# Probabilities times values in three passes over rounded parts, with half of the normalisations on ScalarE, in the first stage of a two-stage attention kernel

**Profiler page.** How to read it: one execution, slowest core, us unless ns; L and a number is a source line. 1 busy time by engine, 2 the same in 40 slices (tenths; PEclk the granted TensorE clock), 3 DMA queues, 4 the chain that set the end, 5 groups by cost and what they waited for, 6 DMA issues and landing times. The chain is left out here.

```text
span 5143.3 us, 131687 instructions
## 1 busy us (share of the span) xinstructions
PE 4691.1 (91%) x46304; PEld 3458.3 (67%) x46304; DVE 4340.6 (84%) x9857; ACT 3513.8 (68%) x11106; POOL 2698.4 (52%) x2522
## 2 busy tenths in 40 slices
PE   7999999997999999999999999999999999999996
PEld 4666666665677676766767667676766767676675
DVE  7888888887888888888888888888888888888886
ACT  3444444446777777777777777777777777777774
POOL 5555555555555555555555555555555555555552
PEclk9999999999999999999999999999999999999998
DMA  1000000002111121111211111111111111111111
GB/s 47 3 3 3 3 3 1 3 3 56 43 43 43 43 54 40 45 45 40 54 44 43 45 43 42 52 44 42 45 43 51 43 43 45 40 50 45 41 43 52
DMA packets 106090, 188.92 MB, mean 37 GB/s; under 512 B 20064, under 2 KB 26976, under 8 KB 105056
## 3 DMA queue, kind: packets, MB, share of 16 engines
q1 hardware_dynamic: 105440, 180.50, 13.3%
HBM read 25.23 MB, written 4.19 MB: 6 GB/s over the span
## 5 line engine op out<-in xcount | busy, mean ns | idle before, releaser
L1058 ACT ACTIVATE pr<-SB,nms,inv 128x96 f32<-128x96 f32 x3072 | 1280.7, 426 | 380.3 <-DVE nms L1228 376.9
L739 POOL TENSOR_TENSOR pr<-pr,rs 128x384 f32<-128x384 f32 x768 | 634.9, 827 | 1643.8 <-DVE rs L1237 1643.8
L723 POOL TENSOR_TENSOR rot<-rot,t 128x512 f32<-128x512 f32 x768 | 1031.3, 1343 | 5.2 <-DVE t L1149 5.2
L1024 ACT ACTIVATE sq<-Q 128x512 f32<-128x512 f32 x768 | 459.2, 598 | 483.0 <-PE Q L791 465.9
L789 PE MATMUL Q<-whi,xs_hi 128*128 128x512 f32 x1152 | 544.9, 473 | 190.6 <-DVE kT L1166 186.4
L1058 ACT ACTIVATION_READ_ACCUMULATOR pr<-SB,nms,inv 128x1 f32 x3072 | 610.7, 199 | 0.0
L1221 DVE TENSOR_REDUCE SB<-SB 128x4 f32<-128x384 f32 x768 | 432.1, 563 | 189.7 <-PE SB L819 182.3
L1147 DVE TENSOR_TENSOR rot<-Q,tab 128x512 f32<-128x512 f32 x768 | 531.0, 691 | 5.8 <-ACT sq L1024 4.6
L833 PE MATMUL OB<-prT,v 96*64 96x64 f32 x12288 | 527.3, 228 | 0.6 <-issue 0.6
L350 PE MATMUL OB<-probsT,vg 128*128 128x512 f32 x1024 | 525.8, 596 | 0.0
L1149 DVE TENSOR_TENSOR t<-Q,tab 128x512 f32<-128x512 f32 x768 | 522.4, 680 | 0.0
(11 more groups left out here) (147 smaller groups left out, 10207.4 us busy)
## 6 DMA issues: line engine op xcount, KB each, us to landing
v<-vt SPq DMA_DIRECT2D x384, 192.0 KB, 2.6
v<-vt SPq DMA_DIRECT2D x384, 128.0 KB, 2.4
v<-vt SPq DMA_DIRECT2D x288, 64.0 KB, 1.9
stage<-in_next SPq DMA_DIRECT2D x47, 224.0 KB, 3.0
v<-vz SPq DMA_DIRECT2D x96, 64.0 KB, 1.9
fw<-in_fw SPq DMA_DIRECT2D x6, 537.0 KB, 3.9
wo<-in_wo SPq DMA_DIRECT2D x6, 512.0 KB, 4.5
x_scratch<-x1s SPq DMA_DIRECT2D x8, 256.0 KB, 2.0
```

The costliest lines, as they stand in the source:

```text
L723: pool.tensor_tensor(rot[:, c, :], rot[:, c, :], t2[:, c % 2, :], ALU.add).then_inc(S["rot0"], 1)
L739: pool.tensor_tensor(pr[:, k % 2, :, :], pr[:, k % 2, :, :], rs[:, k % 2, :].unsqueeze(2).to_broadcast([P, 4, KEYS]), ALU.mult).then_inc(S ...
L1024: nc.scalar.activation(sq[:, c % 2, :], UNIT[c][:, :], ACT.Square).then_inc(S["sq"], 1)
L1058: nc.scalar.activation(pr[:, k % 2, unit, :], SH[:, h, j * KEYS:(j + 1) * KEYS], ACT.Exp, bias=nms[:, k % 2, unit:unit + 1], scale=inv[:, ...
```

**Starting point.**

| | before |
|---|---|
| time, median of 3 runs | 5147.69 us (5147.48 to 5149.05) |
| profiled execution: its time, its span | 5145.12 us, 5143.3 us |
| busy share of the span: PE, DVE, ACT, POOL | 91%, 84%, 68%, 52% |
| busy share from 300 to 900 us (first stage): PE, DVE, ACT, POOL | 96%, 84%, 48%, 54% |
| TensorE clock granted in that stretch | 0.98 to 1.00 of full speed |

**Computes.**

```python
def _L0_attn_ref(x, Wqkv, bqkv, Wpre, Wpost, Wout, bout):
    ...
    q = apply_rope(q)
    k = apply_rope(k)
    logits = jnp.einsum('bhid,bhjd->bhij', q, k) * SCALE
    logits = jnp.einsum('bhij,gh->bgij', logits, Wpre)
    attn = jax.nn.softmax(logits, axis=-1)
    attn = jnp.einsum('bhij,gh->bgij', attn, Wpost)
    out = jnp.einsum('bhij,bhjd->bhid', attn, v)
    out = out.transpose(0, 2, 1, 3).reshape(b, n, DIM)
    return out @ Wout.T + bout
...
x = x + _layernorm(_L0_attn_ref(_layernorm(x, axis=-1), ...), axis=-1)
x = x + _layernorm(_L0_ffn_ref(_layernorm(x, axis=-1), ...), axis=-1)
```

**Change tried.**

- The weighted values and the transposed probabilities are kept as a rounded part (`hi`, float32r) and a remainder (`lo`). The product becomes three passes, hi x hi, hi x lo and lo x hi, in place of one in float32.
- ScalarE copies every transposed tile out of PSUM as the high part; VectorE then makes the low part, the tile in PSUM minus the high part. Before, each of them copied every second tile.
- GpSimd writes the weighted values in float32 (`vgf`), ScalarE rounds them (one copy a head), GpSimd subtracts.
- The division by the row sums stays on VectorE for even tiles; for odd ones it is an activation on ScalarE.
- Two buffers of the second stage are allocated in that stage's scope.

```diff
 # GpSimd
+                    def weigh_v(b, g):
...
+                        pool.tensor_tensor(
+                            vgf[:, g % 2, :, :].rearrange("p t (h e) -> p t h e", e=A_HD),
+                            vA[:, bass.ds(TILES * (b % 2), TILES), :].rearrange("p t (h e) -> p t h e", e=A_HD),
+                            w, ALU.mult).then_inc(s_vgf, 4)
+
+                    def low_v(b, g):
+                        base = 64 * b
+                        at_least(pool, s_vgh, base + 4 * g + 4)
+                        pool.tensor_tensor(vg[1][:, g % 2, :, :], vgf[:, g % 2, :, :], vg[0][:, g % 2, :, :],
+                                           ALU.subtract).then_inc(s_vg, 4)
...
                         for g in range(A_HEADS):
+                            weigh_v(b, g)
                             if g < A_HEADS - 2:
                                 weigh_q(b, g + 2)
...
-                            at_least(pool, s_av, base + 4 * (g - 1))
-                            w = wpost[:, g:g + 1, :].unsqueeze(3).to_broadcast([P, TILES, A_HEADS, A_HD])
-                            pool.tensor_tensor(
-                                vg[:, g % 2, :, :].rearrange("p t (h e) -> p t h e", e=A_HD),
...
+                            low_v(b, g)
 # TensorE, step s
                             f = s - 3
...
-                                pe.wait_ge(s_pn, base + f + 1)
-
-                                if f % 2 == 0:
-                                    at_least(pe, s_pe_dve, base + f)
-                                else:
-                                    at_least(pe, s_pe_act, base + f - 1)
+                                if f % 2:
+                                    pe.wait_ge(s_pn_act, base + f + 1)
+                                else:
+                                    pe.wait_ge(s_pn_dve, base + f + 2)
+                                at_least(pe, s_pt_lo, base + f - 1)
...
-                                pe.matmul(OB[:, :], vg[:, h % 2, j, :], probsT[:, h % 2, j, :],
-                                          start=(h == 0 and j == 0),
+                                pe.matmul(OB[:, :], vg[0][:, h % 2, j, :], probsT[0][:, h % 2, j, :],
+                                          start=(h == 0 and j == 0), stop=False)
+                                pe.matmul(OB[:, :], vg[0][:, h % 2, j, :], probsT[1][:, h % 2, j, :],
+                                          start=False, stop=False)
+                                pe.matmul(OB[:, :], vg[1][:, h % 2, j, :], probsT[0][:, h % 2, j, :], start=False,
                                           stop=(h == -1 and j == TILES - 1)).then_inc(s_av, 1)
 # ScalarE, step s
                             f = s - 4
-                            if f % 2 == 1 and not (first and f < 0) and not (tail and f >= 0):
+                            if not (first and f < 0) and not (tail and f >= 0):
                                 g, i = divmod(f, TILES)
                                 act.wait_ge(s_pt, base + f + 1)
                                 at_least(act, s_av, base + 4 * (g - 1))
-                                nc.scalar.copy(probsT[:, g % 2, :, i * P:(i + 1) * P],
-                                               TBK[1][:, :].rearrange("p (j q) -> p j q", j=TILES)
-                                               ).then_inc(s_pe_act, 2)
+                                nc.scalar.copy(probsT[0][:, g % 2, :, i * P:(i + 1) * P],
+                                               TBK[f % 2][:, :].rearrange("p (j q) -> p j q", j=TILES)
+                                               ).then_inc(s_pt_hi, 1)
                             if not tail:
                                 act.wait_ge(s_nm, base + s + 1)
                                 at_least(act, s_pt, base + s - 3)
                                 nc.scalar.activation(probs[:, s % 4, :], LB[s % 4][:, :], ACT.Exp,
...
+                            f = s - 2
+                            if f % 2 and not (first and f < 0) and not (tail and f >= 0):
+                                act.wait_ge(s_rc, base + f + 1)
+                                nc.scalar.activation(probs[:, f % 4, :], probs[:, f % 4, :], ACT.Copy,
+                                                     scale=rsum[:, f % 4:f % 4 + 1]).then_inc(s_pn_act, 2)
+                            g, i = divmod(s, TILES)
+                            if i == 2 and not tail:
+                                act.wait_ge(s_vgf, base + 4 * g + 4)
+                                at_least(act, s_av, base + 4 * (g - 1))
+                                nc.scalar.copy(vg[0][:, g % 2, :, :], vgf[:, g % 2, :, :]).then_inc(s_vgh, 4)
 # VectorE, step s
                             f = s - 4
-                            if f % 2 == 0 and not (first and f < 0) and not (tail and f >= 0):
+                            if not (first and f < 0) and not (tail and f >= 0):
                                 h, r = divmod(f, TILES)
-                                dve.wait_ge(s_pt, base + f + 1)
-                                at_least(dve, s_av, base + 4 * (h - 1))
-                                dve.tensor_copy(probsT[:, h % 2, :, r * P:(r + 1) * P],
-                                                TBK[0][:, :].rearrange("p (j q) -> p j q", j=TILES)
-                                                ).then_inc(s_pe_dve, 2)
+                                dve.wait_ge(s_pt_hi, base + f + 1)
+                                dve.tensor_tensor(probsT[1][:, h % 2, :, r * P:(r + 1) * P],
+                                                  TBK[f % 2][:, :].rearrange("p (j q) -> p j q", j=TILES),
+                                                  probsT[0][:, h % 2, :, r * P:(r + 1) * P],
+                                                  ALU.subtract).then_inc(s_pt_lo, 1)
                             f = s - 2
                             if not (first and f < 0) and not (tail and f >= 0):
                                 dve.wait_ge(s_exp, base + f + 1)
                                 dve.reciprocal(rsum[:, f % 4:f % 4 + 1], sums[:, f % 4:f % 4 + 1]).then_inc(s_rc, 1)
-                                dve.wait_ge(s_rc, base + f + 1)
-                                dve.tensor_scalar(probs[:, f % 4, :], probs[:, f % 4, :], rsum[:, f % 4:f % 4 + 1],
-                                                  None, ALU.mult).then_inc(s_pn, 1)
+                                if f % 2 == 0:
+                                    dve.wait_ge(s_rc, base + f + 1)
+                                    dve.tensor_scalar(probs[:, f % 4, :], probs[:, f % 4, :],
+                                                      rsum[:, f % 4:f % 4 + 1], None, ALU.mult).then_inc(s_pn_dve, 2)
                             if not tail:
                                 dve.wait_ge(s_lg, base + s + 1)
                                 dve.tensor_reduce(nmx[:, i:i + 1], LB[i][:, :], AX_X, ALU.max,
```

More of the change, by code:

```diff
@@ L96, in build @@
         wlo = sb("wlo", [P, 2 * 3 * INNER], dtype=F32R)
-        wo = sb("wo", [P, 2, PAIRS * DIM])
-        fw = sb("fw", [P, FW])
         ctab = sb("ctab", [P, 4 * TILES, HD])
@@ L141, in build @@
         s_qg = sem("s_qg")
+        s_vgf = sem("s_vgf")
+        s_vgh = sem("s_vgh")
         s_vg = sem("s_vg")
@@ L146, in build @@
         s_rc = sem("s_rc")
-        s_pn = sem("s_pn")
+        s_pn_dve = sem("s_pn_dve")
+        s_pn_act = sem("s_pn_act")
         s_pt = sem("s_pt")
-        s_pe_dve = sem("s_pe_dve")
-        s_pe_act = sem("s_pe_act")
+        s_pt_hi = sem("s_pt_hi")
+        s_pt_lo = sem("s_pt_lo")
         s_av = sem("s_av")
@@ L183, in build @@
             qg = [sb(f"qg_{n}", [P, 2, SEQ], actx, F32R) for n in ("hi", "lo")]
-            vg = sb("vg", [P, 2, TILES, DIM], actx)
+            vgf = sb("vgf", [P, 2, TILES, DIM], actx)
+            vg = [sb(f"vg_{n}", [P, 2, TILES, DIM], actx, F32R) for n in ("hi", "lo")]
             probs = sb("probsA", [P, 4, SEQ], actx)
@@ L188, in build @@
             rsum = sb("rsum", [P, 4], actx)
-            probsT = sb("probsT", [P, 2, TILES, SEQ], actx)
+            probsT = [sb(f"probsT_{n}", [P, 2, TILES, SEQ], actx, F32R) for n in ("hi", "lo")]
             oT = sb("oT", [P, SEQ], actx)
@@ L249, in weigh_q @@
                                            ALU.subtract).then_inc(s_qg, 4)
+                    def weigh_v(b, g):
+                        base = 64 * b
+                        w = wpost[:, g:g + 1, :].unsqueeze(3).to_broadcast([P, TILES, A_HEADS, A_HD])
+                        pool.tensor_tensor(
[3 more added lines that the diff above has]
+                    def low_v(b, g):
+                        base = 64 * b
+                        at_least(pool, s_vgh, base + 4 * g + 4)
+                        pool.tensor_tensor(vg[1][:, g % 2, :, :], vgf[:, g % 2, :, :], vg[0][:, g % 2, :, :],
+                                           ALU.subtract).then_inc(s_vg, 4)
                     def body(b, first=False, last=False):
@@ L260, in body @@
```

(12 more changed lines are left out.)

**Predicted.** VectorE and ScalarE, taking turns in the first stage, were to bound the kernel: 2.63 + 0.57 + 0.14 + some 0.15 us, 3.5 us a step against 2.21; over 512 steps 660 us more, 5,800 us (5,640 to 6,020).

**After the run.** Slower: a run takes 13.8% more time than it did.

| | before | after |
|---|---|---|
| time, median (lowest to highest) | 5148.36 us (5147.48 to 5149.05) | 5859.39 us (5855.06 to 5861.19) |
| after over before, 95% interval | | 1.138 (1.136 to 1.140) |
| profiled execution: its time, its span | 5145.12 us, 5143.3 us | 5855.06 us, 5853.3 us |

A forecast was written before the change was run, and what follows sets the result against it.

The forecast's parts named there:

- this circle: First stage: VectorE and ScalarE hand every step to and fro through maximum, exponential, copy and subtraction; 3.5 us a step in all.
- the four instructions: First stage, each step: maximum 0.69, exponential 0.69, copy 0.58 and subtraction out of PSUM 0.67 us, together 2.63 us.
- 0.15 us for the rest: First stage, each step: reciprocal, semaphores and unhidden layernorm and rotary work of the sequence, some 0.15 us.
- The divisions: Every second step: both normalisations, 0.56 us on VectorE and about 0.58 us on ScalarE, 0.57 us a step on average.
- The term most off: ScalarE, every fourth step: rounding the weighted values adds a copy of 0.58 us, 0.14 us a step.
- TensorE's gain vanishes: Probabilities-values product: three passes need about 0.72 us instead of 1.02; at most 0.30 us a step removed, lost in waits.
- a fall of TensorE's clock: TensorE's clock may fall in its gaps, one of the ways to the range's high end, 6,020 us.
- strongest way to the other side: If both queues kept a step of slack, TensorE would set the pace, saving 0.30 us x 512: 4,995 us; faster 0.04.
- The added work itself: Rival from the experiments: added copies, subtractions and passes cost the time; maximum first would take no less than 5,700 us.
- The division on ScalarE as the main cause: Rival from the experiments: this division alone in the kernel before gives half of the loss or more, 5,500 us and over.
- its added operations: GpSimd: its third and fourth operation a head have room.
- the contention with it: Waits and contention with GpSimd may add 0.4 us a step, one of the ways to the high end, 6,020 us.

**Why the prediction was right.**

The forecast was 5,800 us (5,640 to 6,020), and 5,859 us were measured.

**The main cause.** The changed kernel is 711 us slower because VectorE and ScalarE wait for each other in every step. VectorE's subtraction of tile s-4 stands ahead of its maximum of tile s; the subtraction needs a copy which ScalarE makes behind the exponential of tile s-1; and that exponential needs the maximum of s-1. In 900 us of the first stage VectorE waited 410.3 us for the copies, and ScalarE 444.7 us for the maxima. With the maximum moved ahead of the subtraction and nothing else changed the kernel took 5,556 us, 303 us less; with ScalarE's rounding of the weighted values moved two steps later as well, 5,280 us, 579 us less. All copies, subtractions, passes and divisions are in that kernel: 81% of the loss is the order of the queues. Both engines hold back what stands behind a waiting instruction: in the changed kernel's timeline the transposes that start at 1308.87 us have ended by 1309.99, and ScalarE's copy of them starts at 1311.99, behind an exponential that waited 2.02 us for its maximum. The Trainium skill says so on the page "Perfetto Trace Analysis", section "Tensor Engine Instruction (MATMUL, LD_WEIGHTS)", in a remark: the execution queues of ScalarE, VectorE and GpSimd are strictly first in, first out, while TensorE's can pull weight loads ahead. The trace agrees with it for ScalarE.

**The circle and its sum.** The prediction named this circle (maximum, exponential, copy, subtraction, next maximum) and summed it to 3.5 us a step; 3.59 were measured, and 0.09 us x 512 is 46 of the 59 us that the forecast was short. The terms agree less well than the total. From maximum to maximum a step with neither division nor rounding took 2.72 us on average, where the four instructions and 0.15 us for the rest made 2.78; the 0.15 came from no row. The divisions added 0.64 us a step and not 0.57: ScalarE's takes 0.71 us and not a copy's 0.58. The term most off was ScalarE's rounding of the weighted values, 0.14 us a step in the forecast: the step that has it took 3.68 us, 0.96 more, which is 0.24 us a step. One term too large beside two too small brought the total nearer than its parts, and that much is luck; the path and its four instructions are not.

**TensorE's gain vanishes.** The prediction put the three passes at 0.72 us in place of 1.02, and held that TensorE waits anyway. The passes start 0.23 us apart at the clock's high level, as forecast. With two of the three taken out the kernel was 38 us faster, where 0.46 us x 512 = 236 us would have gone if TensorE had set the pace.

**The clock.** The prediction had a fall of TensorE's clock at the high end of its range. It did fall, to 0.85 to 0.88 granted in the first stage, from 0.98 to 1.00: after TensorE had been idle for 3.38 us the passes started 0.43 us apart instead of 0.23. These are the levels of 1.2 and 2.4 GHz. The Trainium skill, page "TensorE: Matmul & The Clock Gate", section "Wait — 56ns, not 53.3ns?", gives 426.7 and about 215.7 ns from start to start for 512 columns; the trace agrees at the low level, and its 0.23 us at the high one is some 14 ns longer. The fall isn't what cost the 711 us: with two passes left out the granted clock was lower still, 0.78 to 0.80, and the kernel 38 us faster, and moving ScalarE's rounding away from its wait for TensorE gave back 60 us. That wait aside, VectorE and ScalarE wait for TensorE 1.9 of 900 us. With the maximum and the rounding both moved in their queues the clock was back at 0.97 to 0.98.

**What the prediction missed.** It counted ScalarE's rounding of the weighted values as 0.58 us a head (0.62 measured) and didn't see that it waits for a product that TensorE makes one step further on. Behind the circle this wait is small: moving the rounding two steps later and nothing else gained 60 us (5,799 us). Once the maximum was moved, the wait took 163.6 of 900 us and kept 276 us of the loss (5,556 to 5,280 us). And its strongest way to the other side, 4,995 us if the two queues kept a step of slack, is not what slack gives: with both orders mended the kernel still takes 5,280 us, 135 us more than before. The division on ScalarE alone, put into the kernel before, costs 121 us (5,265 us), because TensorE's transposes then wait for it behind the next exponential, 106.6 us over the stage. With both orders mended they wait 139.8 us for it, so it is likely also what is left of the 135 us; no run took the division out of that kernel.

**The rivals.** The added work itself: excluded for 579 us, since it stays while they go. The division on ScalarE as the main cause: with the division back on VectorE and the three passes kept, the kernel took 5,909 us, so the loss belongs to the passes' copies and subtractions and where they stand, not to the division. GpSimd: it had room for its added operations, as forecast (busy 38% of the stretch from 600 to 900 us), and the contention with it that the forecast put at its high end doesn't show in the circle, where VectorE's 125 divisions from 600 to 1500 us all took 0.49 us.

**What to carry to other kernels.**

Before moving work between two engines with in-order queues, follow every new wait once round: if an instruction of step s on one engine waits for one that stands behind step s-1 of another, which itself waits for the first engine's step s-1, the busy times of both add up each step, whatever slack their busy shares show. The cure adds no work: put what others wait for (here the maximum, 303 us back) ahead of what waits. Taking the new subtraction a step later should do the same and wasn't tried. After one such hold is loosened look at the waits again, as a second one may stand right behind it: here a wait of 11.9 us in 900 became 163.6. A short wait in every round may not be named in the list at all: compare the time of a whole step with and without the instruction.

**What the runs showed of the hardware that wasn't expected.**

A division by a per-row factor on ScalarE from SBUF to SBUF took 709 ns for 128x512, a copy of the same size out of PSUM 576 ns, a cast in SBUF 619 ns. VectorE's division of the same size averaged 487 ns in the changed kernel, 559 before, and 698 with all divisions on VectorE. The mean moves with GpSimd: most divisions take 0.49 us in each of the three, and all 53 long ones (over 0.6 us) of the last and all 60 of the kernel before end 0.27 to 0.30 us behind the end of a GpSimd operation. The extra time lies inside the division's own duration, not in idle time ahead of it. No run took GpSimd's work away, so that this is the cause is not shown.
